# GpSimd stages the gather row numbers itself, one column behind each gather

## What was changed

The copy of the row numbers leaves ScalarE. GpSimd copies step 0's eight columns at the start, and then, behind gather k of step j, column k for step j + 1, each with a semaphore increment. The first copy for a step waits for the DMAs that read that ring place last, and a step's first gather now waits for eight increments a step instead of one. The waits on `scaled` and `scored` stay as they were.

```diff
             def gather(turn, r, first):
                 j = turn * STEP_RING + r
-                pool.wait_ge(idx_staged, j + 1)
+                pool.wait_ge(idx_staged, (j + 1) * KT)
                 if not first:
                     pool.wait_ge(scaled, j - (STEP_RING - 1))
                 pool.nop(nofuse=True)
@@ -874,6 +874,13 @@
                     pool.indirect_dma_start(got[:, r, k, :], None, table,
                                             bass.IndirectOffsetOnAxis(ap=st_idx[:, r, k:k + 1], axis=0))\
                         .then_inc(gathered[r], 16)
+                    if not isinstance(j, int) or j + 1 < STEPS:
+                        if k == 0 and (not first or r == STEP_RING - 1):
+                            before = turn if r == STEP_RING - 1 else turn - 1
+                            pool.wait_ge(gathered[(r + 1) % STEP_RING], before * (16 * KT) + 16 * KT)
+                        nc.gpsimd.tensor_copy(st_idx[:, (r + 1) % STEP_RING, k:k + 1],
+                                              g.col_idx[:, ds((j + 1) * KT + k, 1)]).then_inc(idx_staged, 1)
+            nc.gpsimd.tensor_copy(st_idx[:, 0, :], g.col_idx[:, 0:KT]).then_inc(idx_staged, KT)
             for r in range(STEP_RING):
                 gather(0, r, True)
@@ -898,9 +905,6 @@
         @block.scalar
         def _(act):
-            def stage_idx(turn, r):
-                nc.scalar.copy(st_idx[:, r, :], g.col_idx[:, ds((turn * STEP_RING + r) * KT, KT)]).then_inc(idx_staged, 1)
-
@@ -911,14 +915,10 @@
             def one_turn(turn, first, last):
                 for r in steps_of(last):
-                    if not isinstance(turn, int) or (turn + 1) * STEP_RING + r < STEPS:
-                        stage_idx(turn + 1, r)
                     if exists(last, r, 1):
                         t, q = later(turn, r, 1)
                         weigh(t, q, first and r + 1 < STEP_RING)
                     guest.scalar(act, turn, r)
-            for r in range(STEP_RING):
-                stage_idx(0, r)
             weigh(0, 0, True)
             all_turns(act, one_turn)
```

## What the kernel has to compute

```python
hW = h @ W + b
s = hW @ a_src.T
d = hW @ a_dst.T
for head in range(HEADS):
    e = jax.nn.leaky_relu(s[row, head] + d[col, head], negative_slope=SLOPE)
    ...
    alpha = ex / den[row]
    outs.append(jax.ops.segment_sum(alpha[:, None] * hW[col], row, num_segments=N))
```

## Where the time went without the edit

| | before |
|---|---|
| median of 3 runs | 6648.59 us (6644.39 to 6656.63) |
| the profiled execution, its own time | 6648.31 us |
| its span | 6646.1 us |
| mean granted TensorE clock | 0.856 |
| busy PE / PEld | 4949.5 us (74%) / 3538.5 us (53%) |
| busy DVE / ACT | 4375.1 us (66%) / 1781.1 us (27%) |
| busy POOL (GpSimd) | 3452.4 us (52%) |

### Profiler output for the unedited kernel

The page is one execution under the profiler, slowest core; times in us unless marked ns, Lnnn a source line. Parts: engine busy times, 40 slices in busy tenths (PEclk is TensorE's granted clock), DMA queues, the critical chain, the costliest instruction groups (busy, mean ns, idle before and its releaser), DMA issues. The chain is left out here.

```text
span 6646.1 us, 98252 instructions
## 1 busy us (share of the span) xinstructions
PE 4949.5 (74%) x21196; PEld 3538.5 (53%) x21197; DVE 4375.1 (66%) x8953; ACT 1781.1 (27%) x4856; POOL 3452.4 (52%) x3669
## 2 busy tenths in 40 slices
PE   1456666777676774699767776778887867999999
PEld 1345555555555552366544444455555546666665
DVE  8987778888887888622566666666667656333333
ACT  7322322323222323122320000012222215333332
POOL 0117777777777774144147777777777744000000
PEclk8668888888888886799888888887778778999999
DMA  1012222222222222322455555555555533000001
GB/s 59 16 42 58 58 56 56 57 57 58 58 56 58 56 57 67 110 64 64 143 146 139 139 139 139 138 143 146 146 146 150 146 98 84 5 5 9 5 5 39
DMA packets 380650, 534.53 MB, mean 80 GB/s; under 512 B 119263, under 2 KB 240118, under 8 KB 380406
## 3 DMA queue, kind: packets, MB, share of 16 engines
q0 software_dynamic: 139648, 299.92, 18.8%
q1 hardware_dynamic: 240886, 233.29, 11.6%
HBM read 475.96 MB, written 56.96 MB: 80 GB/s over the span
## 5 line engine op out<-in xcount | busy, mean ns | idle before, releaser
L874 POOL DMA_INDIRECT got<-table,st_idx x3232 | 3075.9, 952 | 1017.2 <-issue 960.6
L949 PE MATMUL ps_sum<-weighted,hot 128*128 128x260 f32 x6464 | 1847.2, 444 | 186.1 <-DVE acc L1023 181.4
L949 PEld LDWEIGHTS ps_sum<-weighted,hot 128*128 128x128 f32 x6464 | 1383.9, 225 | 602.2 <-DVE acc L1023 275.3
L1023 DVE TENSOR_TENSOR acc<-acc,ps_sum 128x260 f32 x1664 | 707.4, 425 | 775.8 <-PE ps_sum L949 629.2
L935 PE MATMUL ps_score<-score_split,hot_t 128*128 x3232 | 248.2, 185 | 985.1 <-DVE z L1003 940.9
L1015 DVE TENSOR_TENSOR weighted<-got,ps_weight 128x2048 f32<-128x2048 f32 x404 | 921.6, 2281 | 5.1 <-ACT weighted L910 0.8
L935 PEld LDWEIGHTS ps_score<-score_split,hot_t 128*128 128x128 bf16 x3232 | 192.4, 100 | 1168.0 <-issue 1150.2
L907 ACT ACTIVATE ps_weight<-z 128x32 f32<-128x32 f32 x404 | 81.2, 201 | 2661.4 <-DVE z L1003 2661.4
L3057 DVE SCALAR_TENSOR_TENSOR x_res<-ps_yf,comb,x_res 128x256 f32 x392 | 189.6, 484 | 639.0 <-PE ps_yf L2965 639.0
L974 DVE TENSOR_TENSOR hot<-ps_score,row_loc 128x1024 f32<-128x1024 f32 x404 | 492.0, 1218 | 6.8 <-issue 0.2
L2945 PE MATMUL ps_hf<-acc,ws_f 128*128 (+2 forms) x896 | 348.3, 542 | 6.0 <-ACTq L2992 6.0
(11 more groups left out here) (533 smaller groups left out, 7383.3 us busy)
## 6 DMA issues: line engine op xcount, KB each, us to landing
spread<-row_list SPq DMA_DIRECT2D x404, 256.0 KB
got<-table,st_idx POOLq DMA_INDIRECT x3232
gate_xin<-ball_rows SPq DMA_DIRECT2D x98, 128.0 KB, 2.2
got_y_e<-y_rows SPq DMA_DIRECT2D x10, 896.0 KB
table<-row_e SPq DMA_DIRECT2D x50, 130.0 KB, 3.3
ball_rows<-xt SPq DMA_DIRECT2D x10, 640.0 KB, 4.7
mix_xin<-ball_rows SPq DMA_DIRECT2D x49, 128.0 KB, 2.0
xn_rows<-xs_m SPq DMA_DIRECT2D x49, 128.0 KB, 1.7
```

Source lines behind the costliest of these rows:

```text
L874: pool.indirect_dma_start(got[:, r, k, :], None, table, bass.IndirectOffsetOnAxis(ap=st_idx[:, r, k:k + 1], axis=0))\
L949: last = nc.tensor.matmul(ps_g[:, p % 2, 0:AW], hot[:, r % 2, k, :], weighted[:, r % 2, k, :], start=(k == n * p), stop=(k == n * p + n - 1))
L1023: nc.vector.tensor_tensor(acc[:, ds(b * AW, AW)], acc[:, ds(b * AW, AW)], ps_g[:, p % 2, 0:AW], ALU.add).then_inc(added, 1)
```

## Timing with the edit

Run time went up by 8.8%.

| | before | after |
|---|---|---|
| median | 6647.92 us (6644.39 to 6657.26, 8 runs) | 7235.26 us (7233.76 to 7237.80, 8 runs) |
| span of the profiled execution | 6646.1 us | 7228.5 us |
| mean granted TensorE clock | 0.856 | 0.827 |

The change made the kernel slower: the ratio is 1.0881, with a 95% interval of 1.0869 to 1.0893, or 587 us.

What follows compares the result with a forecast made beforehand. The prediction took GpSimd's gathers to set the pace in both aggregate stages, about 4040 of 6646 us. Copies at about 330 us, plus 20 for the first gathers' waits, less 5, were put at 6980 us, range 6320 to 7110.

Steps and rivals of the forecast that it cites:

- GpSimd sets the pace, so a ns on the cadence is paid 3232 times: Both aggregate stages: gathers follow every 1.25 us, about 4040 of 6646 us; each added ns per gather costs 3.2 us.
- The first gather's wait for the copy just ahead, put at 0.05 us x 404 = 20 us: Start of each step: the first gather waits for the copy just ahead, estimated at 0.05 us x 404 = 20 us.
- The copy, taken as mostly unhidden at about 0.10 us a gather, 330 us in all: Between gathers: most of each added GpSimd copy is not hidden, about 0.10 us a gather, 330 us in all.
- The serial bounds of 98 to 139 ns: GpSimd copies run serially: 3232 times a memset's 98 ns or an iota's 139 ns, 317 to 449 us.
- The 0.30 us gap may be exchanged for the copy and the kernel be faster, near 6330 us: Between gathers: a copy replaces the gap, 0.1 us off the cadence, near 6330 us; faster by over 0.2% had chance 0.40.
- The other added waits, for DMAs three steps old, cost nothing: Ahead of the copies: the added waits are for DMAs three steps old and should cost nothing.
- 5 us back at the start of the stages, as ScalarE's copies are gone: Gathers waited twice for ScalarE's copies, 27.3 us in all; removing the 404 copies was credited with about 5 us.

## Review

### Why the prediction was wrong

The main cause of the 587 us by which the kernel became slower is that GpSimd, which set the pace of both aggregate stages with a gather every 1.25 us, got two new charges, and the larger is a wait on itself: the first gather of each step now waits for a copy that GpSimd issued just ahead of it. Moving that wait's data one step earlier, with all the copies left in place, took the kernel from 7235.3 to 6904.5 us: **331 us are that wait**, here called the fresh wait. The remaining **258 us, from 6646.1 to 6904.5, are the copies** between gathers. The two add up to 589 us, as the kernel before took 1.8 us less beside these runs. A kernel with the fresh wait and one copy of all eight columns a step took 6985.6 us, one with such a copy and no fresh wait 6690.1 us: 296 us between them, the wait once more.

- **GpSimd sets the pace, so a ns on the cadence is paid 3232 times: right.** The gathers, the copies and the idle time before them grew by 605.0 us and the span by 582.4. The stretch from the first gather to the last grew from 2033 to 2359 us in the first layer and from 2031 to 2312 in the second, 607 us in all. Of these 607 us, some 17 came back after the last gather: the other engines had kept up with the slower gathers, and the last scaling of rows started 22.6 us behind the last gather (6040.8 against 6018.2) instead of 39.0 (5457.4 against 5418.4). Another 7 came back between the two stages.
- **The first gather's wait for the copy just ahead, put at 0.05 us x 404 = 20 us: the step that failed.** It cost 331 us. The gap was 0.81 us instead of 0.15, which makes 322.0 - 399 x 0.15 = 262 us, and with it came 32 gaps of up to 1.77 us, ahead of gathers that usually have 0.15, some 51 us more; without the wait the gathers and copies were also recorded 25 us shorter in all. The prediction had taken the wait for a short delay between two neighbouring instructions of one engine. Its rows had no wait of GpSimd for itself, but the trace of the kernel before has four gathers for which GpSimd stood at a wait that another engine ended, and they show the price. This is the longest of the two for TensorE (start and duration of the matmuls waited for, then of the gather):

```profile
5413.32 0.58 PE L935 MATMUL ps_score<-score_split,hot_t 128*128 x4
...
5414.66 0.94 POOL L874 DMA_INDIRECT got<-table,st_idx  x1 [4.73 <-PE ps_score L935]
```

  The matmuls end at 5413.90 and the gather starts 0.76 us later; so did the other one. The first gathers of the two layers started 0.92 and 0.86 us after the end of the ScalarE copy that they waited for. Behind a fresh copy it is 0.75 to 0.85 us. So it is not the price of waiting for oneself: in each of these cases GpSimd came to a wait that was not met yet, and 0.75 to 0.92 us passed between the end of what it waited for and the gather. The change made that happen once a step. The Trainium skill, page "GPSIMD Engine Reference", section "Instruction dispatch", says that a GpSimd instruction can read stale data in partitions which a different one of the engine's cores wrote in the instruction just before, and that a wait on the producer's semaphore has to stand between the two. By that page the wait could not simply be left out, and no run here shows what leaving it out would do; the runs show what it costs, and that one more step of lead makes it free.
- **The copy, taken as mostly unhidden at about 0.10 us a gather, 330 us in all: right in kind, too large by about a quarter.** The terms as stated, 0.10 x 3232 = 323 us with 20 more and 5 less, come to 338 us and 6987; the prediction wrote 330 and 6980, a slip that decides nothing. Between gathers the cadence rose from 1.25 to 1.325 us, 0.075 us, and the kernel with the copies but without the fresh wait lost 258 us. The serial bounds of 98 to 139 ns came from a memset and an iota; with each copy made twice the kernel took 7312.9 us, 408 more, so a further copy cost 128 ns, inside those bounds.
- **The 0.30 us gap may be exchanged for the copy and the kernel be faster, near 6330 us: half of it happens, and it does not pay.** The gap fell to 0.15 us with a copy in it, but a copy of 0.19 us and 0.03 more on the gather outweigh the 0.15.
- **The other added waits, for DMAs three steps old, cost nothing: borne out.** With a copy behind each gather and two steps of lead, the `gathered` wait is in place, for DMAs of two steps earlier, and no gap is longer than 0.3 us but those ahead of the first gather of each stage (0.8 and 0.7 us). The wait for `scored` ahead of a step's second four gathers, which the change kept, ended 0.8 us of idle time.
- **5 us back at the start of the stages, as ScalarE's copies are gone: some 2 us, too small to matter.** The 27.3 us for which the first gathers waited became 25.2 us with GpSimd's own copy in them; the first gather started 0.7 us earlier in the first layer (492.9 against 493.6).

With the wait's term at 331 us instead of 20 and the copies' at 258 instead of 323, the sum of the prediction gives 7232 us, with 7235 measured. The range up to 7110 us was too narrow because it let only the copy's size vary and held the wait at 20 us.

### What to carry to other kernels

On an engine that sets the pace, first count how often it comes to a wait that is not met yet, its own last instruction included: here such a wait cost 0.66 us each time, over three times the 0.19 us recorded for the copy it waited for. Produce the data one step earlier, where a ring has room for it; here that made the wait free. Small work was better left on the engine that was idle: the copies were off the path on ScalarE and cost 44 us on GpSimd in the cheapest form run here. If such copies must move, fewer and wider ones are cheaper: with the same lead, one copy of eight columns a step cost 44 us in all, and eight of one column cost 258.

### What the runs showed that was not expected

- The idle gap between two indirect DMAs on GpSimd is 0.30 us, and 0.15 us when a small copy stands between them; the gather behind a copy then takes 0.97 instead of 0.95 us or less. It is a property of what stands ahead, as with one copy a step only the gather behind it changes.
- In the two kernels in which a step's first gather waits for a fresh copy, and in none of the three with a lead of two steps (longest gap without a releaser 0.3 us), every third turn of the loop had one gap, of 1.5 to 1.8 us, ahead of the second gather of its third step, 16 times a stage. The two kernels with eight copies a step, one with these gaps and one without, issue the same gathers and copies in the loop. What the gap is was not found out. In the changed kernel it is the sequencer, the part of GpSimd that takes its instructions in order and hands them on, that comes late: it hands on a register instruction at 4418.20 us, 0.22 us ahead of the gather at 4418.42. No packet of the instruction queues was moved between 3816 and 4841 us, where eight of the gaps lie. That the gap comes only where the sequencer's lead is gone (next point) fits a delay that is otherwise hidden behind running instructions, but that is an argument, not a measurement.
- Nearly all of the fresh wait lies between GpSimd's sequencer and its execution, not in the copy's completion. In the changed kernel the semaphore's update is recorded 0.01 us after the copy's recorded end, and the sequencer's record of the wait follows 0.03 us behind that end (median of 402 steps; at most 0.13). The gather starts 0.74 us after this record (0.72 to 0.75), and it is the same with one copy a step. For one step start, where the copy ends at 4414.70 and the gather starts at 4415.48, the wait's record is:

```profile
L869 POOLq EVENT_SEMAPHORE  x1: 43/43/43, 4414.7 to 4414.7; - x1
```

  In the kernel before, the sequencer passed a step's waits 15.1 us (median) ahead of the step's first gather, and with copies two steps ahead 8.1 us. So what the fresh wait takes away is the lead of the sequencer, and without it each step's first gather shows the whole 0.74 us. What the sequencer and the engine do in them no kernel here separates.
